# Attention step on TensorE: both key scores first, row scores in pairs

## What was changed

The row score that stood between the two key scores goes behind the first values, and the last row scores of the step come in a pair behind the second values:

```diff
-STEP_ORDER = (("keys", 0), "tile", ("keys", 1), ("values", 0), "tile", "tile", ("values", 1), "tile")
+STEP_ORDER = (("keys", 0), ("keys", 1), ("values", 0), "tile", "tile", ("values", 1), "tile", "tile")
```

## The program it belongs to

```python
q, k, v = jnp.moveaxis(qkv, 2, 0)
scale = HD ** (-0.5)
attn = jnp.einsum('blhd,bmhd->bhlm', q, k) * scale
attn = jax.nn.softmax(attn, axis=-1)
out = jnp.einsum('bhlm,bmhd->blhd', attn, v).reshape(B, L, D)
```

## Where the time went without the edit

| | before |
|---|---|
| median of 3 runs | 909.44 us (906.59 to 909.74) |
| the profiled execution, its own time | 909.97 us |
| its span, slowest core | 907.7 us |
| spans of the eight cores | 898.1 to 907.7 us |
| PE busy | 685.2 us (75%) |
| DVE busy | 665.9 us (73%) |
| ACT busy | 539.0 us (59%) |
| window 680 to 720 us (layer 2's attention): PE, DVE, ACT busy | 39.46, 38.80, 30.91 us of 40 |

### Profiler output for the unedited kernel

The page is one execution under the profiler, slowest core; times in us unless marked ns, Lnnn a source line. Parts: engine busy times, 40 slices in busy tenths (PEclk is TensorE's granted clock), DMA queues, the critical chain, the costliest instruction groups (busy, mean ns, idle before and its releaser), DMA issues. The chain is left out here.

```text
span 907.7 us, 16965 instructions; the slowest of 8 cores (898.1 to 907.7 us)
## 1 busy us (share of the span) xinstructions
PE 685.2 (75%) x5329; PEld 349.6 (39%) x5329; DVE 665.9 (73%) x1376; ACT 539.0 (59%) x685; POOL 258.1 (28%) x246
## 2 busy tenths in 40 slices
PE   0235773356589999999874887899999998465886
PEld 0113332224455333333352476643333335244574
DVE  3578948789866999999326468599999952887632
ACT  4887872148544698777853624347777786254422
POOL 1123226456624004000002833400630000354443
PEclk9997696558889999999996997999999999678897
DMA  8995100030042101000004003310100000311000
GB/s 240 330 306 191 41 1 1 1 135 17 1 144 74 37 5 34 2 2 1 2 1 150 1 1 132 96 37 2 37 2 2 2 2 1 105 47 42 0 2 12
DMA packets 18613, 50.78 MB, mean 56 GB/s; under 512 B 3920, under 2 KB 10973, under 8 KB 15966
## 3 DMA queue, kind: packets, MB, share of 16 engines
q1 hardware_dynamic: 18520, 49.70, 17.5%
q10 hardware_dynamic: 8, 0.00, 0.0%
HBM read 45.16 MB, written 4.47 MB: 55 GB/s over the span
## 5 line engine op out<-in xcount | busy, mean ns | idle before, releaser
L2919 ACT ACTIVATE arena<-ps 128x1024 f32<-128x1024 f32 x256 | 247.9, 1022 | 74.2 <-PE ps L2773 73.4
L2867 DVE TENSOR_REDUCE arena<-ps 128x1 f32<-128x512 f32 x448 | 275.9, 683 | 9.4 <-PE ps L2743 7.1
L2789 PE MATMUL ps<-arena 128*32 128x256 f32 x2048 | 158.6, 390 | 3.4 <-issue 1.2
L2743 PE MATMUL ps<-arena 48*128 48x512 bf16 x480 | 150.4, 380 | 1.2 <-DVE arena L2864 0.8
L2773 PE MATMUL ps<-arena 49*128 49x512 bf16 x512 | 114.9, 381 | 4.8 <-ACT arena L2919 4.7
L2743 PEld LDWEIGHTS ps<-arena 48*128 48x128 bf16 x480 | 40.7, 93 | 122.8 <-issue 118.5
L2072 POOL TENSOR_TENSOR arena<-arena,neghalf 128x4 f32<-128x4 f32 (+1 forms) x12 | 16.9, 1407 | 239.3 <-DVE arena L2038 131.0
L163 ACT ACT_TABLE_LOAD x15 | 19.2, 1283 | 99.6 <-PEq L3005 22.8
L2206 PE MATMUL ps<-arena,w 128*128 128x512 bf16 (+1 forms) x244 | 63.5, 427 | 14.8 <-DVE arena L2198 12.7
L2789 PEld LDWEIGHTS ps<-arena 128*32 128x32 f32 x2048 | 43.4, 108 | 69.2 <-issue 63.8
L1455 PE MATMUL ps<-ident,arena 128*128 128x128 f32 x108 | 20.2, 346 | 49.2 <-DVE arena L1350 18.3
(11 more groups left out here) (392 smaller groups left out, 1235.5 us busy)
## 6 DMA issues: line engine op xcount, KB each, us to landing
arena<-in_ada_w SPq DMA_DIRECT2D x6, 1536.0 KB, 22.0
arena<-in_w SPq DMA_DIRECT2D x9, 1024.0 KB, 11.7
arena<-qk SPq DMA_DIRECT2D x72, 64.0 KB, 2.2
qk<-arena SPq DMA_DIRECT2D x16, 256.0 KB, 2.2
arena<-in_cond_w SPq DMA_DIRECT2D x1, 3584.0 KB, 14.7
arena<-in_w SPq DMA_DIRECT2D x3, 768.0 KB, 8.9
arena<-in_ada_w SPq DMA_DIRECT2D x1, 1792.0 KB, 10.7
arena<-in_w SPq DMA_DIRECT2D x7, 256.0 KB, 18.1
```

The source lines that it names most:

```text
L2743: return nc.tensor.matmul(m.ps[:, bank:bank + BANK], q_st[rows, s, j // 2, q * P:(q + 1) * P], k_st[rows, s, j // 2, half * BANK:(half + 1 ...
L2789: mm = nc.tensor.matmul(m.ps[32 * j:32 * j + 32, PV_BANK + cols.start:PV_BANK + cols.stop], v_st[:, h // 2 % 2, t, j, :], prob[:, step % S ...
L2867: nc.vector.tensor_reduce(maxes[:, h % 2, col, half:half + 1], m.ps[:, bank:bank + BANK], AX.X, ALU.max).then_inc(maxed.sem, 1)
L2919: nc.scalar.activation(prob[:, step % SLOTS, 2 * r:2 * r + 2, :].rearrange("p j n -> p (j n)"), m.ps[:, (2 + 2 * r) * BANK:(4 + 2 * r) * B ...
```

## Forecast, written ahead of the run

VectorE's maxima were taken to bound the row-score steps of layers 1 and 2. About 12 us lost in plain steps, less 4.8 us won at transposed maxima, gave net about 7 us slower: 916 us, range 905 to 930 us.

## On the chip

New time over old: 1.0277, so slower.

| | before | after |
|---|---|---|
| median | 909.41 us (906.59 to 909.74, 4 runs) | 933.13 us (931.18 to 934.27, 4 runs) |
| ratio | | 1.0277 (95% interval 1.0262 to 1.0292) |
| span of the profiled execution | 907.7 us | 930.8 us |
| PE, DVE, ACT busy of the 40 us from 680 us | 39.46, 38.80, 30.91 us | 37.97, 35.92, 27.86 us |

The changed kernel is 23.7 us slower.

A forecast was written before the change was run, and what follows sets the result against it.

The forecast's parts named there:

- VectorE bounds these steps and TensorE has slack: Attention steps of layers 1 and 2: VectorE's four maxima take 2.46 us a step and hardly idle; TensorE has some slack.
- The loop through the second row score of a pair: Plain steps: the second row score waits for a bank, making 2.61 us against 2.46 us, about 12 us over about 80.
- The way out that was named: Plain steps: the loop closes within 2.46 us, only the 4.8 us are won, 904 us; no chance of its own.
- The steps with a transposed maximum win back 4.8 us: About 14 transposed maxima: two row scores ahead of the transpose may hide the 0.34 us wait behind each, 4.8 us.
- The exponentials have room either way: Steps with row scores: the exponentials have room in either order; no size was given.
- The miss named for the other side: A stall that also holds back the exponentials, near 930 us; no chance of its own.

## Review

### Why the prediction was right in its direction and wrong in its size

The main cause of the 23.7 us: the change puts two row scores side by side ahead of the key scores. A row score is TensorE's product of 128 queries with 512 keys, of which VectorE takes the maximum of each row; the key scores are what ScalarE's exponentials read. All row scores share a ring of three PSUM banks, used in turn, and the bank of the second one of a pair is free only when VectorE has read the first of the pair before. TensorE takes its matmuls in their order, so the key scores, the values and the next pair all wait behind that one row score. A plain step, one without a transpose, went from about 2.46 us, four maxima of VectorE back to back, to 2.64 us. With the row scores taken apart and the key scores left together the kernel took 911.3 us; with VectorE's reads of half the width the two orders lay 9.3 us apart and not 23.7 us. The rest of the loss, nearly 9 us, is in the steps that also transpose maxima or outputs through the same ring.

How the 23.7 us are made up can be read from ScalarE's exponentials, two a step, whose starts give the steps of one block. After:

```profile
363.92 1.94 ACT L2919 ACTIVATE arena<-ps 128x1024 f32<-128x1024 f32 x2 [0.70 <-PE ps L2773]
...
371.92 1.94 ACT L2919 ACTIVATE arena<-ps 128x1024 f32<-128x1024 f32 x2 [0.75 <-PE ps L2773]
375.63 1.94 ACT L2919 ACTIVATE arena<-ps 128x1024 f32<-128x1024 f32 x2 [1.77 <-PE ps L2773]
...
380.90 1.94 ACT L2919 ACTIVATE arena<-ps 128x1024 f32<-128x1024 f32 x2 [0.70 <-PE ps L2773]
...
384.14 1.94 ACT L2919 ACTIVATE arena<-ps 128x1024 f32<-128x1024 f32 x2 [1.09 <-PE ps L2773]
386.78 1.94 ACT L2919 ACTIVATE arena<-ps 128x1024 f32<-128x1024 f32 x2 [0.70 <-PE ps L2773]
```

And before:

```profile
364.59 1.94 ACT L2919 ACTIVATE arena<-ps 128x1024 f32<-128x1024 f32 x2
367.15 1.94 ACT L2919 ACTIVATE arena<-ps 128x1024 f32<-128x1024 f32 x2 [0.62 <-PE ps L2773]
370.48 1.94 ACT L2919 ACTIVATE arena<-ps 128x1024 f32<-128x1024 f32 x2 [1.39 <-PE ps L2773]
...
375.41 1.94 ACT L2919 ACTIVATE arena<-ps 128x1024 f32<-128x1024 f32 x2 [0.57 <-PE ps L2773]
...
378.30 1.94 ACT L2919 ACTIVATE arena<-ps 128x1024 f32<-128x1024 f32 x2 [0.81 <-PE ps L2773]
...
385.63 1.94 ACT L2919 ACTIVATE arena<-ps 128x1024 f32<-128x1024 f32 x2
```

The block, eight steps, took 21.04 us before (364.59 to 385.63) and takes 22.86 us (363.92 to 386.78). The step with the outputs' transpose went from 3.33 us (367.15 to 370.48) to 3.71 us (371.92 to 375.63), the step with the maxima's from 2.89 us (375.41 to 378.30) to 3.24 us (380.90 to 384.14), and the six others together from 14.82 to 15.91 us, 0.18 us each. There are twelve steps of either transposed kind in the two layers and about 80 others that carry row scores: 12 x 0.38 + 12 x 0.35 + 80 x 0.18 = 23.2 us, against 23.7 us measured.

Point by point:

- VectorE bounds these steps and TensorE has slack: right, with little slack. With the reads halved and the old order the kernel fell to 892.6 us, and a plain step took 2.22 to 2.42 us there for most of a block.
- The loop through the second row score of a pair, 2.61 us by the sum against 2.46 us, so 12 us in 80 plain steps: right in kind and slightly short. The loop measured 2.64 us. The hand-over from VectorE to TensorE was put at 0.10 us and is 0.15 us: 0.12 us from the end of the read to the row score's weight load, and 0.03 us more to its matmul. The plain steps give about 14 us. The way out that was named, that the loop closes within the 2.46 us, did not occur.
- The steps with a transposed maximum win back 4.8 us, 0.34 us in each of 14: this is the step that failed. Two row scores do come ahead of the transpose, as forecast, but two more follow it ahead of the key scores, and each waits for a read (382.80 and 383.40 us in the changed kernel's timeline, the key scores only at 383.52 us). The next pair then stands behind the key scores and the values, at 384.70 us. Before, one row score stood between the key scores and bridged that stretch. VectorE's wait grew from 0.34 to 0.63 us and the step by 0.35 us: 4.2 us lost, in the twelve such steps that carry row scores, where 4.8 us had been booked as won.
- The steps with the outputs' transpose were left out of the sum, without a reason: 0.38 us more each, 4.6 us. The transpose itself waits 0.34 us for a maximum (4.0 us in twelve waits, none before). There, too, no row score stands between it and the next values, and VectorE waits 0.53 us after it has normalized the outputs. With only the pair kept in the plain steps, the transposed maximum back between the two halves of the values and a row score right behind the outputs' transpose, the kernel took 928.4 us. The step with the maxima's transpose then took 2.97 us and the one with the outputs' 3.32 us, nearly as before the change (2.89 and 3.33 us).
- The exponentials have room either way: right. ScalarE waits 96.6 us for key scores, against 73.4 us, while the key scores wait hardly longer for exponentials, 5.8 us against 4.7 us; and with the key scores together but the row scores apart the kernel lost 0.2%.
- The miss named for the other side, a stall that also holds back the exponentials, near 930 us, came closest to the measured time. The key scores do stand behind the waiting row score, and the exponentials start later by it. Its 930 us was not added up from terms, so that it lies near is no confirmation of it.

Taken together: 12 us should have been 14 us, -4.8 us should have been about +4 us, and nearly 5 us were missing. That makes 23 us in place of 7 us.

Two rules of the Trainium skill stand behind this. "PSUM — Partial Sum Buffer", section "The four PSUM rules", says that one matmul output takes at most one bank, 512 fp32 columns. The row scores in this trace are 512 columns wide, so each fills a bank. In this kernel banks 2 to 5 hold key scores, bank 6 the values, and banks 0, 1 and 7 are the ring. "TensorE: Matmul & The Clock Gate", section "Step-by-step: what each phase is for", says of TensorE's queue that weight loads can be pulled ahead but that the matmuls stay in program order. The trace agrees with the second half (no key score passes the waiting row score: 383.40 us, then 383.52 us); the waiting row score's own load did not come ahead of the wait (386.00 us, 0.12 us after the read's end).

### What to carry to other kernels

When the order of work on an in-order engine is changed, write down the loop for each buffer of a ring: who writes it, when it is read, who waits for it, and what stands behind the waiter. With pairs side by side in a ring of three, the second of a pair waited for the read of the first of the pair before, and the wait hit what stood behind it, here the key scores. Check the irregular steps apart, each as a step of its own: two of eight steps in a block here, and nearly 9 of the 23.7 us.

### What was not expected of the hardware

- Maxima that follow one another start 0.616 us apart (275.9 us over 448) though each lasts 0.683 us; four of them behind a wait last 2.48 us from the first's start to the last's end. So a wait that the profile shows as 0.15 or 0.16 us costs a step 0.18 us: 2.48 + 0.16 = 2.64 us from start to start (362.34 to 364.98 us in the changed kernel), against 4 x 0.616 = 2.46 us.
- From the end of VectorE's read to the start of the matmul that waits for its bank it is 0.15 us, both with reads of 0.68 us and of 0.42 us. With the longer read 0.12 us of it lie before the weight load.
